# Moving a normalisation of a layered kernel from VectorE to ScalarE, as scale and shift columns made on GpSimd

## The chip, the cores and the metric

One core of a Trainium2 chip runs the whole program. The metric is the device time of one execution in microseconds, the median of several runs. The core's engines work side by side, each through its own list of instructions in order: TensorE (PE, with its weight loads shown as PEld), VectorE (DVE), ScalarE (ACT), GpSimd (POOL), and SyncE (SP), which only issues transfers here. They meet through semaphores: an instruction may wait for a count, and raises one when it ends.

## The reference

A small language-model tower over 4 x 1024 tokens with 256 features: an embedding made from the 16 bits of the token number through three sine layers, a gated causal scan with a SwiGLU part behind it, and a feed-forward with a quantised piecewise-linear GELU. All of it is computed in float32. What the change touches is the second `_layernorm`, the input of the feed-forward:

```python
def _layernorm(x, axis=-1, eps=1e-05):
    m = jnp.mean(x, axis=axis, keepdims=True)
    v = jnp.var(x, axis=axis, keepdims=True)
    return (x - m) / jnp.sqrt(v + eps)

h = _L0_tok_ref(x, ...)
h = h + _L0_attn_ref(_layernorm(h, axis=-1), ...)
h = h + _L0_ffn_ref(_layernorm(h, axis=-1), L0_ffn_w1, L0_ffn_b1, L0_ffn_w2, L0_ffn_b2)
```

## The kernel before

The 4096 tokens are cut into 8 chunks of 512 (`CH`), each held as four tiles of 128 rows by 256 features (`NT = 4`, tokens on the partitions) or, for the matmuls, as two blocks of 128 features by 512 tokens. The program is a software pipeline with three chunks under way. Pass `i` of the loop does, for chunk `i`, the embedding, first normalisation, the gate, value and decay products, the scan and the second normalisation; for chunk `i-1` the SwiGLU products, the third normalisation and the first part of the feed-forward; and for chunk `i-2` the rest of the feed-forward and the store. There are ten passes, 0 to 9: 0, 1, 8 and 9 are written out and lack the parts whose chunk doesn't exist, 2 to 7 are the full ones and run as a loop of two. The order of each engine's list is written by hand; nothing is scheduled by a program.

Products with weights are made from a high and a low part of each operand in a reduced format, three matmuls for one. So a normalised tile goes from `xn` through eight transposes on TensorE (`to_columns`, L443) into two PSUM banks; ScalarE copies these into the high parts (`hi_parts`, L620), and VectorE makes the low parts (`lo_parts`, L807).

The third normalisation lies in the middle of a pass. On each engine, around it, a full pass has this order:

- TensorE: the last two pieces of the SwiGLU output product (L473), 36 matmuls of the gate, value and decay products (L450), the down product of chunk `i-2` for two of four tiles (L484), then a wait for `xn3_rdy` and the eight transposes of the third normalisation (L443), the down product's third tile, a wait for the low parts, the transposes of the scan's result (L579), two blocks of the feed-forward's first product (L450), and the down product's last tile.
- ScalarE: six tanh of the gate, value and decay products, one for every six matmuls (L717), then the high parts of the third normalisation (L620), then the feed-forward's numbers (L732), the squares for the second normalisation (L736) and the GELU grids (L627, L628).
- VectorE: interpolations left over of chunk `i-2`, `h3` from the SwiGLU product (L914), its statistics (`bn_stats` L846, `bn_aggr` L851, which gives `mv3`), gate times value for both blocks (L931), the scan of block 0 (L940), the third normalisation (`third_norm`, four instructions, L879), the scan of block 1 (L940), the low parts (L807), and the end of chunk `i-2` (`final`, L835 and L841).
- GpSimd: the decay of block 0 (`decay`, L345), variance plus epsilon (`pin3`, L385), its power of -1/2 (`rstd3`, L387), the decay of block 1 (L345), on which the scan of block 1 waits.

`mv3`, `pin3` and `rstd3` are small tiles with a few columns; `mv3` holds mean and variance of each of the four row tiles. The two scan waits are on `dec_rdy`, one count for each decay.

Of the kernel before, what the change touches and what calls it, by code (L numbers as in the profile page):

```python
# [27 lines left out]
P = 128  # L28
# [25 lines left out]
def tower(nc, ids, ids_rows, w_sine, w_emb, impulse, vectors, w_gvd, w_gu, w_out, f_w1, f_w2, f_b2,  # L54
# [9 lines left out]
    with ExitStack() as ctx:  # L64
        def sb(name, shape, dt=F32):
            return ctx.enter_context(nc.sbuf_tensor(name, shape, dt))
# [85 lines left out]
        rstd3 = sb("rstd3", [P, NT])  # L152
        carry = sb("carry", [P, KD])
# [58 lines left out]
        ln3_step, ln3_rdy = (stage(n, k) for n, k in (("ln3_step", 1), ("ln3_rdy", 1)))  # L212
# [13 lines left out]
        def apart(eng):  # L226

            eng.nop(nofuse=True)
# [100 lines left out]
        def _(pool):  # L329
# [23 lines left out]
            def body(i, first, pair_):  # L353
# [28 lines left out]
                if active(first, 1):  # L382
                    wait(pool, mv3_rdy, i - 1, 1)
                    apart(pool)
                    nc.gpsimd.tensor_scalar(pin3[:], mv3[:, :, 1], 1.0, LN_EPS, ALU.mult, ALU.add).then_inc(ln3_step[0], 1)  # L385
                    wait(pool, ln3_step, i - 1, 1)
                    nc.gpsimd.tensor_tensor(rstd3[:], pin3[:], expo[:, 0:NT], ALU.pow).then_inc(ln3_rdy[0], 1)  # L387
# [211 lines left out]
        def _(act):  # L599
# [60 lines left out]
            def body(i, first, pair_):  # L660
# [14 lines left out]

                if active(first, 1):
# [48 lines left out]
                if active(first, 1):  # L725
                    hi_parts(i - 1, t4_mm, xtb, t4_hi)
# [23 lines left out]
        def _(dve):  # L750
# [103 lines left out]
            def body(i, first, pair_):  # L854
# [19 lines left out]
                def third_norm(c):  # L874
                    wait(dve, ln3_rdy, c, 1)
                    if active(first, 0):
                        wait(dve, t1_mm, i, KD)
                    for t in range(NT):
                        ins = V.tensor_scalar(xn[:, t], h3[:, 1 - parity, t], mv3[:, t, 0:1], rstd3[:, t:t + 1],  # L879
                                              ALU.subtract, ALU.mult)  # L880
                    ins.then_inc(xn3_rdy[0], 1)

# [52 lines left out]
                for k in range(KD):  # L935
                    if active(first, 0):
                        wait(dve, dec_rdy, i, k + 1)
                        wait(dve, xs_rdy, i, k + 1)
                        start = carry[:, k:k + 1] if parity else 0.0
                        V.tensor_tensor_scan(gate_t[:, k], dec_t[:, k], val_t[:, k], start, ALU.mult, ALU.add).then_inc(scan_rdy[0], 1)  # L940
                    if k == 0 and active(first, 1):
                        third_norm(i - 1)
# [89 lines left out]
```

## Time and profile before

| | us |
|---|---|
| median of 3 runs | 575.74 (573.74 to 575.95) |
| the profiled execution's own time | 574.39 |
| its span in the profile | 572.3 |

| engine | busy us | share of the span |
|---|---|---|
| PE | 516.1 | 90% |
| DVE | 475.3 | 83% |
| ACT | 287.8 | 50% |
| POOL | 164.2 | 29% |

The span is the time between the first and the last instruction of the profile; 2.1 us of the execution lie outside. The busy shares are averages over stages with different limits, so they don't tell which engine is waited for at a given place. For that there is the chain of work that ended last: 38% of the span on PE, 37% on DVE, 17% "issue" (time in which the engine waited for nothing that the profile shows), 4% on ACT and 2% on POOL. Full passes last 60.6 us and 65.4 us in turn (for one, the transposes of the third normalisation begin at 224.49 us, 289.94 us and 350.60 us).

### The profile page before, as it was taken

What the parts mean: (1) busy time and instruction counts of PE and PEld (TensorE: products, weight loads), DVE (VectorE), ACT (ScalarE), POOL (GpSimd) and SP (SyncE); (2) the same over time, 40 slices, a digit from 0 to 9 for tenths busy, and PEclk for the clock granted to TensorE, in tenths of its full rate; (3) what the DMA queues carried; (4) which work ended last, traced back from release to release, by engine and by line L of the source; (5) the groups of instructions that cost most, each with busy time, mean ns of one, the idle gap of its engine ahead of it and who ended that gap; (6) DMA issues with size and microseconds to landing.
All of it is one profiled execution on the core that took longest, in us unless ns stands there. A gap on an engine that the chain in (4) does not pass through costs nothing.

```text
span 572.3 us, 8293 instructions
## 1 busy us (share of the span) xinstructions
PE 516.1 (90%) x2728; PEld 428.7 (75%) x2728; DVE 475.3 (83%) x907; ACT 287.8 (50%) x524; POOL 164.2 (29%) x172
## 2 busy tenths in 40 slices
PE   8966899989899989998899989998999989897985
PEld 4444787668797879876697879777787879686964
DVE  6746856589979999779979998879979997998697
ACT  4955343756345643744446643654456544552271
POOL 0042652125312532223221632235202532132000
PEclk8979999989899999999999999999999999898996
DMA  8400000000001000100001000100010000100011
GB/s 271 144 2 0 0 1 0 1 1 2 1 1 38 1 0 2 37 2 0 0 1 37 0 0 1 37 2 0 0 37 0 0 1 0 38 0 2 0 38 37
DMA packets 7868, 10.46 MB, mean 18 GB/s; under 512 B 733, under 2 KB 6942, under 8 KB 7838
## 3 DMA queue, kind: packets, MB, share of 16 engines
q1 hardware_dynamic: 7838, 10.12, 5.4%
q8 instruction: 11, 0.18, 0.1%
q14 instruction: 19, 0.16, 0.1%
HBM read 5.93 MB, written 4.19 MB: 18 GB/s over the span
## 4 chain that ended last, share of the span: by engine, by line
PE 38%; DVE 37%; issue 17%; ACT 4%; POOL 2%; DMA 1%; DVEq 0%; POOLq 0%; ACTq 0%; SPq 0%
PE bank L450 20%; PE bank L484 8%; DVE arena L823 7%; DVE arena L820 5%; PE bank L473 4%; DVE arena L889 4%; DVE ffn L830 4%; DVE arena L870 2%; PE bank L443 2%; PE bank L430 2%; DVE arena L893 2%; DVE st L846 2%; DVE arena L813 2%; DVE xt_a_lo L807 2%; DVE arena L814 1%
## 5 line engine op out<-in xcount | busy, mean ns | idle before, releaser
L350 POOL TENSOR_TENSOR sw_lo<-arena,sw_hi 128x512 fp32r<-128x512 f32 x40 | 55.3, 1383 | 136.9 <-ACT sw_hi L695 136.9
L450 PE MATMUL bank<-xt_a_hi,wgu_hi 128*128 128x512 f32 x192 | 77.8, 405 | 10.1 <-DVE xt_a_lo L807 5.9
L473 PE MATMUL bank<-wout_hi,sw_hi 128*128 128x256 f32 x192 | 58.5, 305 | 19.8 <-DVE sw_lo L902 11.7
L450 PE MATMUL bank<-xt_a_hi,wgu_lo 128*128 128x512 f32 x192 | 76.3, 398 | 0.0
L450 PE MATMUL bank<-xt_a_lo,wgu_hi 128*128 128x512 f32 x192 | 76.0, 396 | 0.0
L688 ACT ACTIVATE arena<-bank 128x512 f32<-128x512 f32 x48 | 28.6, 597 | 69.9 <-PE bank L450 56.0
L823 DVE TENSOR_TENSOR arena<-arena 128x512 f32<-128x512 f32 x64 | 58.8, 919 | 2.2
L717 ACT ACTIVATE arena<-bank,vecs 128x512 f32<-128x512 f32 x48 | 33.1, 690 | 53.7 <-PE bank L450 53.7
L732 ACT ACTIVATE arena<-bank,vecs 128x512 int16<-128x512 f32 x64 | 42.8, 680 | 32.8 <-PE bank L450 31.9
L825 DVE SCALAR_TENSOR_TENSOR arena<-arena 128x512 f32<-128x512 f32 x64 | 57.0, 891 | 2.2
L627 ACT ACTIVATE arena<-arena 128x512 f32<-128x512 int16 x64 | 40.1, 626 | 37.0 <-DVE arena L814 37.0
L473 PEld LDWEIGHTS bank<-wout_hi,sw_hi 128*128 128x128 f32 x192 | 38.6, 201 | 25.8 <-ACT sw_hi L695 9.2
L473 PE MATMUL bank<-wout_lo,sw_hi 128*128 128x256 f32 x192 | 56.4, 294 | 0.0
L473 PE MATMUL bank<-wout_hi,sw_lo 128*128 128x256 f32 x192 | 56.3, 293 | 0.0
L484 PE MATMUL bank<-wf_hi,ffn 128*128 128x256 f32 x224 | 55.4, 286 | 0.0
L484 PE MATMUL bank<-wf_lo,ffn 128*128 128x256 f32 x224 | 54.8, 284 | 0.0
L450 PEld LDWEIGHTS bank<-xt_a_hi,wgu_hi 128*128 128x128 f32 x192 | 36.9, 192 | 21.5 <-issue 11.3
L450 PE MATMUL bank<-xt_b_hi,wf_hi 128*128 128x512 f32 x128 | 52.0, 407 | 0.8
L450 PE MATMUL bank<-xt_b_hi,wf_lo 128*128 128x512 f32 x128 | 50.0, 391 | 0.0
L450 PE MATMUL bank<-xt_b_lo,wf_hi 128*128 128x512 f32 x128 | 50.0, 390 | 0.0
L820 DVE TENSOR_TENSOR arena<-arena 128x512 f32<-128x512 f32 x64 | 43.8, 684 | 2.3 <-ACT arena L628 2.3
L628 ACT ACTIVATE arena<-arena,quarter 128x512 f32<-128x512 int16 x64 | 45.4, 710 | 0.0
(110 smaller groups left out, 1233.0 us busy)
## 6 DMA issues: line engine op xcount, KB each, us to landing
out<-arena SPq DMA_DIRECT2D x7, 512.0 KB, 2.9
arena<-f_w SPq DMA_DIRECT2D x2, 1024.0 KB, 12.9
arena<-w_gu SPq DMA_DIRECT2D x1, 1536.0 KB, 8.2
arena<-w_gvd SPq DMA_DIRECT2D x1, 768.0 KB, 4.9
arena<-w_out SPq DMA_DIRECT2D x1, 768.0 KB, 9.9
out<-arena SPq DMA_DIRECT2D x2, 256.0 KB, 2.1
arena<-ids SPq DMA_DIRECT2D x2, 128.0 KB, 3.3
arena<-w_sine SPq DMA_DIRECT2D x1, 192.0 KB, 3.4
```

The costliest lines, as they stand in the source:

```text
L350: nc.gpsimd.tensor_tensor(sw_lo[:, f % RA], th[:, f % 2], sw_hi[:, f % RA].bitcast(F32), ALU.subtract).then_inc(sw_lo_rdy[0], 1)
L450: mm = pe.matmul(dst, lhs, rhs, start=n == 0, stop=n == len(terms) - 1)
L473: mm = pe.matmul(dst, lhs[:, a, rows_], rhs[:, f, :], start=f == 0 and n == 0 and t % 2 == 0, stop=f == FS - 1 and n == 2 and t % 2 == 1, ...
L484: mm = pe.matmul(mmb[use % 4][:, t % 2 * D:(t % 2 + 1) * D], ffn[:, b, t * P:(t + 1) * P], wf2[e][:, b, :], start=b == 0 and e == 0, stop= ...
L627: nc.scalar.activation(g[:, 0], seg[:, b % RM], ACT.Gelu, scale=1.0 / QUANT)
L628: nc.scalar.activation(g[:, 1], seg[:, b % RM], ACT.Gelu, scale=1.0 / QUANT, bias=quarter[:]).then_inc(grid_rdy[0], 1)
L688: nc.scalar.activation(th[:, f % 2], mmb[(GU0 + 2 * f) % 4][:], ACT.Tanh, scale=0.5).then_inc(th_rdy[0], 1)
L717: nc.scalar.activation(gvd[:, g, k], mmb[(GVD0 + n) % 4][:], ACT.Tanh, bias=gvd_b[:, g, k:k + 1], scale=1.0 if g == 1 else 0.5).then_inc(g ...
L732: nc.scalar.activation(num[:, b], src, ACT.Identity, bias=f1_b[:, b:b + 1]).then_inc(num_rdy[0], 1)
L820: V.tensor_tensor(g[:, 1], g[:, 1], g[:, 0], ALU.subtract).then_inc(diff_rdy[0], 1)
L823: V.tensor_tensor(g[:, 1], g[:, 1], num[:, b], ALU.mult).then_inc(prod_rdy[0], 1)
L825: V.scalar_tensor_tensor(out=g[:, 0], in0=g[:, 1], scalar=1.0 / SEG, in1=g[:, 0], op0=ALU.mult, op1=ALU.add).then_inc(interp_rdy[0], 1)
```

## The change

`third_norm` leaves VectorE's list and comes to ScalarE's, behind the six tanh and ahead of the high parts. There it is written as scale times input plus shift, with a scale column `rstd3` and a shift column `shift3` that is minus the mean times `rstd3`. GpSimd makes the shift: one instruction more ahead of `pin3` (`nmean3`, minus the mean), and one more behind the power (`shift3`), with a semaphore wait between power and shift. The power waits in addition for the normalisation of the chunk before (`xn3_rdy`, one chunk behind), since ScalarE reads `rstd3` now. The names of the waits stay: ScalarE's four instructions wait for `ln3_rdy`, and raise `xn3_rdy` for TensorE.

```diff
@@ GpSimd, body @@
                     wait(pool, mv3_rdy, i - 1, 1)
                     apart(pool)
+                    nc.gpsimd.tensor_scalar(nmean3[:], mv3[:, :, 0], -1.0, 0.0, ALU.mult, ALU.add)
                     nc.gpsimd.tensor_scalar(pin3[:], mv3[:, :, 1], 1.0, LN_EPS, ALU.mult, ALU.add).then_inc(ln3_step[0], 1)
                     wait(pool, ln3_step, i - 1, 1)
-                    nc.gpsimd.tensor_tensor(rstd3[:], pin3[:], expo[:, 0:NT], ALU.pow).then_inc(ln3_rdy[0], 1)
+                    wait(pool, xn3_rdy, i - 1, 1, behind=1)
+                    apart(pool)
+                    nc.gpsimd.tensor_tensor(rstd3[:], pin3[:], expo[:, 0:NT], ALU.pow).then_inc(ln3_pow[0], 1)
+                    wait(pool, ln3_pow, i - 1, 1)
+                    nc.gpsimd.tensor_tensor(shift3[:], nmean3[:], rstd3[:], ALU.mult).then_inc(ln3_rdy[0], 1)
...
@@ ScalarE, body @@
+                def third_norm(c):
+                    wait(act, ln3_rdy, c, 1)
+                    if active(first, 0):
+                        wait(act, t1_mm, i, KD)
+                    for t in range(NT):
+                        ins = nc.scalar.activation(xn[:, t], h3[:, 1 - parity, t], ACT.Identity, bias=shift3[:, t:t + 1],
+                                                   scale=rstd3[:, t:t + 1])
+                    ins.then_inc(xn3_rdy[0], 1)
...
                 if active(first, 1):
+                    third_norm(i - 1)
                     hi_parts(i - 1, t4_mm, xtb, t4_hi)
@@ VectorE, body @@
-                def third_norm(c):
-                    wait(dve, ln3_rdy, c, 1)
-                    if active(first, 0):
-                        wait(dve, t1_mm, i, KD)
-                    for t in range(NT):
-                        ins = V.tensor_scalar(xn[:, t], h3[:, 1 - parity, t], mv3[:, t, 0:1], rstd3[:, t:t + 1],
-                                              ALU.subtract, ALU.mult)
-                    ins.then_inc(xn3_rdy[0], 1)
...
-                    if k == 0 and active(first, 1):
-                        third_norm(i - 1)
```

GpSimd's list in the middle of a full pass, before: the decay of block 0, the two instructions for `rstd3`, the decay of block 1, then the power for the second normalisation.

```order
L345 TENSOR_SCALAR arena<-arena 128x512 [waits gvd_th]
L385 TENSOR_SCALAR pin<-mv 128x4 [waits mv3_rdy]
L387 TENSOR_TENSOR rstd<-pin,expo 128x4 [waits ln3_step]
L224 REGISTER_ALU
L345 TENSOR_SCALAR arena<-arena 128x512 [waits gvd_th]
L393 TENSOR_SCALAR pin<-ss 128x4 [waits sq_rdy]
```

The same place with the change:

```order
L347 TENSOR_SCALAR arena<-arena 128x512 [waits gvd_th]
L387 TENSOR_SCALAR nmean<-mv 128x4 [waits mv3_rdy]
L388 TENSOR_SCALAR pin<-mv 128x4
L392 TENSOR_TENSOR rstd<-pin,expo 128x4 [waits ln3_step,xn3_rdy]
L394 TENSOR_TENSOR shift<-nmean,rstd 128x4 [waits ln3_pow]
L226 REGISTER_ALU
L347 TENSOR_SCALAR arena<-arena 128x512 [waits gvd_th]
L400 TENSOR_SCALAR pin<-ss 128x4 [waits sq_rdy]
```

Two instructions have joined the run between the statistics (`mv3_rdy`) and the decay of block 1, and the decay stands behind all four.

ScalarE's list at the end of the six tanh in a full pass, before:

```order
L717 ACTIVATE arena<-bank,vecs 128x512 [waits gvd_mm]
L224 REGISTER_ALU
L717 ACTIVATE arena<-bank,vecs 128x512 [waits gvd_mm]
L224 REGISTER_ALU
L620 ACTIVATE xt_b_hi<-bank 128x512 [waits t4_mm] x2
```

The same place with the change:

```order
L733 ACTIVATE arena<-bank,vecs 128x512 [waits gvd_mm]
L226 REGISTER_ALU
L733 ACTIVATE arena<-bank,vecs 128x512 [waits gvd_mm]
L688 ACTIVATE arena<-arena,shift,rstd 128x256 [waits t1_mm,ln3_rdy]
L688 ACTIVATE arena<-arena,shift,rstd 128x256 x3
L226 REGISTER_ALU
L627 ACTIVATE xt_b_hi<-bank 128x512 [waits t4_mm] x2
```

The four instructions of the normalisation stand between the last tanh and the high parts, and each reads two columns, `shift3` and `rstd3`.

VectorE's list around the two scans in a full pass, before (here SCALAR_TENSOR_TENSOR of L940 is the scan):

```order
L940 SCALAR_TENSOR_TENSOR arena<-arena 128x512 [waits xs_rdy,dec_rdy]
L879 TENSOR_SCALAR arena<-arena,mv,rstd 128x256 [waits t1_mm,ln3_rdy]
L879 TENSOR_SCALAR arena<-arena,mv,rstd 128x256 x3
L940 SCALAR_TENSOR_TENSOR arena<-arena 128x512 [waits xs_rdy,dec_rdy]
L949 COPY carry<-arena 128x2 [waits scan_rdy]
```

The same place with the change:

```order
L939 SCALAR_TENSOR_TENSOR arena<-arena 128x512 [waits gvd_th]
L226 REGISTER_ALU
L939 SCALAR_TENSOR_TENSOR arena<-arena 128x512 [waits gvd_th]
L948 SCALAR_TENSOR_TENSOR arena<-arena 128x512 [waits xs_rdy,dec_rdy] x2
L955 COPY carry<-arena 128x2 [waits scan_rdy]
```

The two scans follow each other, and nothing of the third normalisation is left here.

## Rows read from the trace of the kernel before

**Rows 1.** Chain that ended last, pass 4: start us, length us, what

```profile
278.08 8.19 PE bank L450 x36
...
296.50 1.93 PE bank L484 x16
```

**Rows 2.** Timeline, all engines, pass 4: start us, length us, engine, line, operation, [idle before]

```profile
285.59 1.26 DVE L931 SCALAR_TENSOR_TENSOR arena<-arena 128x512 f32<-128x512 f32 x2
285.83 0.47 POOL L385 TENSOR_SCALAR pin<-mv 128x4 f32<-128x4 f32 x1 [2.13 <-DVE mv L851]
...
286.31 0.69 ACT L717 ACTIVATE arena<-bank,vecs 128x512 f32<-128x512 f32 x1 [0.67 <-PE bank L450]
...
286.38 1.33 POOL L387 TENSOR_TENSOR rstd<-pin,expo 128x4 f32<-128x4 f32 x1
...
286.77 1.22 DVE L940 TENSOR_TENSOR_SCAN arena<-arena 128x512 f32<-128x512 f32 x1
...
287.80 0.63 POOL L345 TENSOR_SCALAR arena<-arena 128x512 f32<-128x512 f32 x1
...
287.90 1.63 DVE L879 TENSOR_SCALAR arena<-arena,mv,rstd 128x256 f32<-128x256 f32 x4
...
289.94 0.38 PE L443 MATMUL bank<-ident,arena 128*128 128x128 f32 x2
```

**Rows 3.** Timeline of DVE, end of the same stretch

```profile
298.45 0.70 DVE L835 SCALAR_TENSOR_TENSOR bank<-bank,b2t 128x512 int32<-128x512 f32 x1 [1.97 <-PE bank L484]
```

**Rows 4.** Timeline, all engines, pass 3

```profile
220.88 0.69 DVE L931 SCALAR_TENSOR_TENSOR arena<-arena 128x512 f32<-128x512 f32 x1
...
221.48 1.28 DVE L940 TENSOR_TENSOR_SCAN arena<-arena,carry 128x512 f32<-128x512 f32 x1
...
224.49 0.38 PE L443 MATMUL bank<-ident,arena 128*128 128x128 f32 x2
```

**Rows 5.** Timeline, all engines, pass 2

```profile
160.13 1.22 DVE L940 TENSOR_TENSOR_SCAN arena<-arena 128x512 f32<-128x512 f32 x1
...
161.01 0.76 POOL L345 TENSOR_SCALAR arena<-arena 128x512 f32<-128x512 f32 x1 [1.28 <-ACT arena L717]
...
163.79 0.38 PE L443 MATMUL bank<-ident,arena 128*128 128x128 f32 x2
```

**Rows 6.** Timeline, all engines, pass 8

```profile
533.82 0.19 POOL L385 TENSOR_SCALAR pin<-mv 128x4 f32<-128x4 f32 x1 [9.12 <-DVE mv L851]
534.10 1.02 POOL L387 TENSOR_TENSOR rstd<-pin,expo 128x4 f32<-128x4 f32 x1
535.15 1.38 DVE L879 TENSOR_SCALAR arena<-arena,mv,rstd 128x256 f32<-128x256 f32 x4 [1.49 <-POOL rstd L387]
...
536.59 0.65 PE L443 MATMUL bank<-ident,arena 128*128 128x128 f32 x4 [0.17 <-DVE arena L879]
```

**Rows 7.** Timeline, all engines, pass 1

```profile
96.49 1.28 DVE L940 TENSOR_TENSOR_SCAN arena<-arena,carry 128x512 f32<-128x512 f32 x1
96.52 0.69 ACT L717 ACTIVATE arena<-bank,vecs 128x512 f32<-128x512 f32 x1 [0.67 <-PE bank L450]
...
97.37 0.82 POOL L345 TENSOR_SCALAR arena<-arena 128x512 f32<-128x512 f32 x1 [2.07 <-ACT arena L717]
...
99.36 0.33 PE L443 MATMUL bank<-ident,arena 128*128 128x128 f32 x1 [1.16 <-DVE arena L879]
```

**Rows 8.** Groups of ACT by line and shape: count, busy us, mean ns, idle before

```profile
L628 ACT ACTIVATE arena<-arena,quarter 128x512 f32<-128x512 int16 x64 | 45.4, 710 | 0.0
...
L627 ACT ACTIVATE arena<-arena 128x512 f32<-128x512 int16 x64 | 40.1, 626 | 37.0 <-DVE arena L814 37.0
L717 ACT ACTIVATE arena<-bank,vecs 128x512 f32<-128x512 f32 x48 | 33.1, 690 | 53.7 <-PE bank L450 53.7
...
L673 ACT ACTIVATE arena<-bank,act_s 128x256 f32<-128x256 f32 x32 | 12.5, 480 | 0.0
```

**Rows 9.** Timeline of ACT, pass 0

```profile
25.27 1.19 ACT L673 ACTIVATE arena<-bank,act_s 128x256 f32<-128x256 f32 x3
```

More of the change, by code:

```diff
@@ L152, in tower @@
         rstd3 = sb("rstd3", [P, NT])
+        nmean3 = sb("nmean3", [P, NT])
+        shift3 = sb("shift3", [P, NT])
         carry = sb("carry", [P, KD])
@@ L211, in tower @@
             ("r2_rdy", 1), ("hx_rdy", 1)))
-        ln3_step, ln3_rdy = (stage(n, k) for n, k in (("ln3_step", 1), ("ln3_rdy", 1)))
+        ln3_step, ln3_pow, ln3_rdy = (stage(n, 1) for n in ("ln3_step", "ln3_pow", "ln3_rdy"))
         stored = stage("stored", 16)
```

## The prediction

> **What bounds the kernel now.** I read the chain of work that ended last first, and in it the stretch of pass 4 from the gate, value and decay products to the last tile of the down product. From 278.08 us to 298.43 us every row of it is TensorE's: the first and the last are in [rows 1], and five rows lie between them, all PE, with no gap. So whatever the third normalisation does here, it costs nothing as long as TensorE finds its result ready, and it costs its full lateness if not. When the stretch ends, VectorE is the one that waits: it has idled 1.97 us for the down product's last tile [rows 3]. From there the chain runs over VectorE to the next pass.
>
> Next I read the timeline of all engines in that stretch. VectorE's four instructions run from 287.90 to 289.53 us, and TensorE's transposes start at 289.94 us, with no wait [rows 2]. The slack is 0.41 us. In pass 3 the transposes start at 224.49 us [rows 4]; passes 5 and 7 repeat pass 3, and pass 6 repeats pass 4, to within 0.02 us. Only in passes 1 and 8 does TensorE wait for the normalisation, 1.16 us and 0.17 us [rows 6, 7].
>
> What stands ahead of the normalisation is GpSimd: `pin3` from 285.83 us and the power until 287.71 us [rows 2]. Both are longer than where VectorE is idle: 0.47 us and 1.33 us here, against 0.19 us and 1.02 us in pass 8 [rows 2, 6]. The reason can be read from the ends. The power lasts 0.31 us too long and so seems to have begun in earnest at 286.69 us, which is 0.16 us ahead of the end of VectorE's second gate-times-value (286.85 us) [rows 2]. The decay that starts under a scan does the same: 0.82 us instead of 0.63 us, so it began in earnest at 97.56 us, 0.21 us ahead of the scan's end at 97.77 us; and 0.76 us instead of 0.63 us in pass 2, at 161.14 us, 0.21 us ahead of 161.35 us [rows 2, 5, 7]. So a GpSimd instruction that comes up while VectorE works on two operands of 512 elements is held until about 0.20 us ahead of that one's recorded end. Once it has begun, the power is not held any more: the scan from 286.77 us ran beside it and neither grew.
>
> The Trainium skill says the same in "SBUF — State Buffer" (Who interferes with whom): a VectorE instruction with two SBUF inputs and a GpSimd instruction that reads SBUF exclude each other, and the later one blocks for the whole of the other. The trace shows a release 0.16 to 0.21 us earlier than "the whole"; by the rule to the letter, five passes would lose 0.2 us more each, 1.0 us on the sum below.
>
> **Part by part.** *VectorE loses* four instructions, 1.63 us a pass [rows 2], 13 us over eight passes. In the full passes this is worth nothing: they lay between the scans under TensorE's stretch, and VectorE waits 1.97 us for TensorE at its end anyway [rows 3].
>
> *ScalarE gains* four instructions of 128x256 that read two columns. No row shows one. An SBUF input with no column costs 0.626 us at 512 elements and one column adds 0.084 us (0.710 against 0.626); 256 elements fewer take off 0.21 us (0.690 against 0.480, both with one column) [rows 8]. That gives 0.626 - 0.210 + 2 x 0.084 = 0.584 us for one. Three in a row of the 0.480 us kind last 1.19 us, so a new one starts every 0.355 us, an overlap of 0.125 us [rows 8, 9]. Four of ours then last 3 x (0.584 - 0.125) + 0.584 = 1.96 us. The cheap end is four of the one-column kind, 3 x 0.355 + 0.480 = 1.55 us; I take 1.96, since its terms are of the same source and count of columns. In the full passes ScalarE is free: the sixth tanh ends at 287.00 us and only the high parts, which need the transposes, come behind [rows 2].
>
> The Trainium skill's price in "ScalarE: Activation LUTs" (What ACT_TABLE_LOAD costs) is 186 ns + 0.833 ns an element + 93 ns for each column, with 93 ns overlap: four would last 2.06 us by it. That would add 0.1 us in each of six passes, 0.6 us to the sum.
>
> *GpSimd gains* two instructions and, above all, a later start of the power. In pass 4: `nmean3` takes the place of `pin3`, 285.83 to 286.30 us. `pin3` comes up 0.08 us later, at 286.38 us, as the power did, and is held by the second gate-times-value until 286.65 us, so it ends at 286.84 us. The power comes up at 286.92 us, and by then the scan has run since 286.77 us and holds it until 287.99 - 0.20 = 287.79 us. This is the term that matters: before, the power slipped in just ahead of the scan. It ends at 288.81 us (1.02 us), the shift runs from 288.89 to 289.08 us (0.19 us, the shortest small instruction, since VectorE idles then), ScalarE starts 0.03 us later (as VectorE does behind the power in pass 8, [rows 6]) and ends at 291.07 us, and TensorE 0.06 us later (536.53 to 536.59, [rows 6]), at 291.13 us instead of 289.94 us: **1.19 us late**. Bounds for the shift are 0.19 us and, if something holds it, 0.47 us as `pin3`.
>
> *Pass 3 and its like:* the scan ends at 222.76 us and releases at 222.56 us; power to 223.58, shift to 223.85, ScalarE from 223.88 to 225.84, TensorE at 225.90 instead of 224.49 us [rows 4]: **1.41 us late**.
>
> *Pass 2:* TensorE comes at 163.79 us. Even a shift held under the scan until 161.15 us would end at 161.34 us and ScalarE at 163.33 us [rows 5]: nothing lost.
>
> *Pass 8:* nothing is held. `nmean3` 533.82 to 534.01, `pin3` from 534.10, power from 534.38 to 535.40, shift 535.48 to 535.67, ScalarE 535.70 to 537.66, TensorE 537.72 instead of 536.59 us [rows 6]: **1.13 us late**, all on the chain.
>
> *Pass 1:* the columns are ready (GpSimd idled 2.07 us ahead of the decay of block 1, more than the 0.55 us that the two new instructions take with nothing in their way), and the sixth tanh ends at 97.21 us. ScalarE runs from 97.09 us, with the overlap, to 99.05 us, TensorE starts at 99.11 instead of 99.36 us [rows 7]: **0.25 us early**.
>
> *The decay of block 1* stands behind the shift: in pass 4 it ends at 289.16 + 0.63 = 289.79 us, the scan of block 1 (1.21 us) at about 291.0 us. Its reader, the second set of transposes, comes about 1.9 us behind the first ones' end, near 294 us: hidden. The added wait of the power for the chunk before has been met a pass earlier: nothing.
>
> *Sum:* 3 x 1.41 (passes 3, 5, 7) + 2 x 1.19 (4, 6) + 1.13 - 0.25 = 4.23 + 2.38 + 0.88 = **7.5 us**. Nothing gives it back: all that follows in the stretch stands behind the transposes on TensorE, and VectorE only waits longer at its end.
>
> **Rivals.** *A: the scan doesn't hold the power* (it is enough that `pin3` is over 0.15 us sooner, or that the scan starts behind it). Then in pass 4 the power runs from 286.92 to 287.94, ScalarE from 288.24 to 290.20, TensorE 290.26: 0.32 us late; in pass 3, where the second gate-times-value releases at 221.37 [rows 4], 224.98: 0.49 us. Sum 3 x 0.49 + 2 x 0.32 + 1.13 - 0.25 = 3.0 us. For it: the margin is 0.15 us. Against: the four held instructions above.
>
> *B: A, and the four cost 1.55 us.* Passes 3 and 4: 0.08 and 0; pass 8: 0.72; pass 1: 0.66 early. Sum 0.3 us, no change.
>
> *C: faster.* If in the full passes VectorE set the end of the stretch, its 1.63 us would come back in each of six, 9.8 us. It decides as soon as VectorE is late for the down product's last tile. Against: the 1.97 us of idle there [rows 3], and nothing in the stretch but TensorE in the chain [rows 1].
>
> *D: more than forecast.* If the shift is held as well (0.28 us) and the release comes at the scan's full end (0.20 us), five passes lose 0.48 us more: 7.5 + 2.4 = 9.9 us.
>
> **The numbers.** The sum is made against the profiled execution, 574.39 us: 581.9 us. That run lies 1.35 us below the median of the three, inside their spread; I set the forecast between the two, 574.39 + 0.7 + 7.5 = 582.6 us. With the cheap four (1.55 us) the forecast's mechanism gives 7.5 - 6 x 0.41 - 0.41 = 4.6 us, with D 9.9 us. Chances: forecast 0.60, A 0.17, B 0.10, C 0.04, D 0.09. The range takes in A at the low end, 574.4 + 3.0 = 577.4, and D at the upper, 575.7 + 9.9 = 585.6: 577.0 to 586.0 us. A measurement of this kernel tells 0.5%, 2.9 us, from no change. A lies on that line and is halved; so slower is 0.60 + 0.09 + 0.08 = 0.77, same 0.19, faster 0.04.
>
> **What would show it.** In the profile after: the power (L392) at about 1.9 us instead of 1.33 in passes 3 to 7, ending 0.20 us before the scan's end plus 1.02; the four activations at 0.58 us each, ending some 2.0 us behind the shift; TensorE's transposes with a wait of 1.2 to 1.4 us put down to ScalarE in passes 3 to 8, and VectorE's wait at the end of the stretch longer by the same. Passes 1 and 2 no later than before. Wrong would be: transposes without a wait, a power of 1.0 us, or a VectorE that no longer waits at the end of the stretch.

## The result, and the profile after

| | before | changed |
|---|---|---|
| median, us | 575.46 (573.74 to 576.74, 6 runs) | 580.62 (579.88 to 581.79, 6 runs) |
| the profiled execution, us | 574.39 | 580.64 |
| its span, us | 572.3 | 578.9 |

The ratio is 1.0096, with a 95% interval of 1.0075 to 1.0117: the change costs 5.2 us of the median, 6.6 us of the span between the two profiles. Slower was forecast, at 582.6 us in a range of 577.0 to 586.0 us. Here and below the medians are of all runs, and the ratios of fast runs alone: an execution more than 1.5% above the fastest of the same kernel counts as slow.

First the page of the changed kernel: busy time, share of the span, instructions.

```profile
PE 518.7 (90%) x2728; PEld 431.2 (74%) x2728; DVE 464.0 (80%) x875; ACT 304.2 (53%) x556; POOL 171.3 (30%) x188
```

VectorE lost 11.3 us of work and ScalarE gained 16.4 us. The engine that was relieved is the one that fills 37% of the chain, and the time went up all the same. The stretch of pass 4 shows why. This is the timeline there, columns as in [rows 2], here and below without ScalarE's tanh and TensorE's products (start us, length us, engine, line, operation, idle before and what ended it):

```profile
285.51 0.38 DVE L868 BATCH_NORM_AGGREGATE mv<-st 128x2 f32<-128x6 f32 x4
285.81 1.26 DVE L939 SCALAR_TENSOR_TENSOR arena<-arena 128x512 f32<-128x512 f32 x2
286.05 0.47 POOL L387 TENSOR_SCALAR nmean<-mv 128x4 f32<-128x4 f32 x1 [2.12 <-DVE mv L868]
286.58 0.54 POOL L388 TENSOR_SCALAR pin<-mv 128x4 f32<-128x4 f32 x1
286.99 1.21 DVE L948 TENSOR_TENSOR_SCAN arena<-arena 128x512 f32<-128x512 f32 x1
287.29 1.71 POOL L392 TENSOR_TENSOR rstd<-pin,expo 128x4 f32<-128x4 f32 x1 [0.17 <-POOL pin L388]
289.08 0.20 POOL L394 TENSOR_TENSOR shift<-nmean,rstd 128x4 f32<-128x4 f32 x1
289.31 2.08 ACT L688 ACTIVATE arena<-arena,shift,rstd 128x256 f32<-128x256 f32 x4 [2.09 <-POOL shift L394]
289.36 0.63 POOL L347 TENSOR_SCALAR arena<-arena 128x512 f32<-128x512 f32 x1
290.02 1.22 DVE L948 TENSOR_TENSOR_SCAN arena<-arena 128x512 f32<-128x512 f32 x1 [1.82 <-POOL arena L347]
...
291.44 0.77 PE L450 MATMUL bank<-ident,arena 128*128 128x128 f32 x5 [1.12 <-ACT arena L688]
```

The power (L392) comes up 0.30 us after the scan of block 0 has begun, lasts 1.71 us instead of 1.33 us, and ends at 289.00 us, 1.0 us behind the point 0.20 us ahead of the scan's end. ScalarE had idled 2.09 us for the shift, and TensorE then waits 1.12 us for ScalarE where it waited for nothing before. VectorE, without the normalisation, idles 1.82 us between its scans, for GpSimd's decay. Its freed time became a wait. It waits again for ScalarE's high parts, 1.32 us ahead of the low parts (0.33 us in the kernel before), so its wait for the down product at the end of the stretch is no longer than it was [rows 3]:

```profile
300.02 0.70 DVE L852 SCALAR_TENSOR_TENSOR bank<-bank,b2t 128x512 int32<-128x512 f32 x1 [1.97 <-PE bank L491]
```

The chain of work that ended last, one line a piece in order of time (start us, length us, what; pieces under 0.2 us left out), now leaves TensorE in this stretch and goes over GpSimd and ScalarE:

```profile
284.00 1.42 DVE st L863 x4
285.67 0.23 DVE mv L868 x2
286.05 0.47 POOL nmean L387
286.58 0.55 POOL pin L388
287.29 1.71 POOL rstd L392
289.08 0.21 POOL shift L394
289.36 0.46 issue
289.82 1.58 ACT arena L688 x3
291.44 1.09 PE bank L450 x8
```

To see where all of the 6.6 us are, I took two marks in every pass: the low part of the last SwiGLU piece on VectorE (L902 before, L910 after, ahead of the stretch), and the second normalisation on VectorE (L976, L982, behind it).

| from the mark ahead to the mark behind, us | pass 2 | 3 | 4 | 5 | 6 | 7 |
|---|---|---|---|---|---|---|
| before | 28.88 | 27.42 | 27.36 | 27.41 | 27.35 | 27.42 |
| after | 28.87 | 29.07 | 28.70 | 29.01 | 28.75 | 29.09 |

| from the mark behind to the next pass's mark ahead, us | 2 to 3 | 3 to 4 | 4 to 5 | 5 to 6 | 6 to 7 | 7 to 8 |
|---|---|---|---|---|---|---|
| before | 33.27 | 38.09 | 33.25 | 37.94 | 33.28 | 35.14 |
| after | 33.24 | 37.10 | 33.24 | 37.21 | 33.26 | 35.03 |

The stretch with the normalisation costs 7.7 us more over passes 3 to 7 and nothing in pass 2. The rest of the passes gives 1.9 us back, nearly all of it behind passes 3 and 5. From the mark ahead in pass 8 to the end it is 1.2 us more, and up to the mark ahead in pass 2 it is 0.4 us less: 7.7 - 1.9 + 1.2 - 0.4 = 6.6 us.

One thing in the first table is not what it seems. In passes 5 and 6 of the changed kernel's profile TensorE doesn't wait for the normalisation at all. Its products ahead of it are slower instead, as the granted clock shows in these stretches (stretch, length; each engine's busy us; granted clock, 1.00 being 2.4 GHz; transfers):

```profile
210.50:225.60 15.10, 13.69 (x80) 12.09 (x80) 12.66 (x24) 6.34 (x11) 4.25 (x6) 1.00 0.01 2
276.60:291.40 14.80, 13.72 (x80) 12.09 (x80) 12.60 (x25) 6.42 (x11) 4.17 (x6) 1.00 0.00 0
338.50:353.70 15.20, 15.06 (x80) 13.30 (x81) 12.87 (x24) 6.46 (x11) 4.04 (x6) 0.89 0.00 1
404.80:419.80 15.00, 15.00 (x81) 13.53 (x82) 12.69 (x25) 6.37 (x11) 4.01 (x6) 0.89 0.00 0
466.80:482.00 15.20, 13.70 (x81) 12.10 (x81) 12.72 (x24) 6.39 (x11) 4.24 (x6) 1.00 0.00 1
```

Passes 3, 4 and 7 (first, second and last row) run at full clock and idle 1.1 to 1.5 us; passes 5 and 6 run part of the stretch at 1.2 GHz, are busy to the last and need the same 15 us. The chain of pass 5 has the SwiGLU pieces and the 36 matmuls at

```profile
338.64 2.02 PE bank L480 x12
340.66 9.42 PE bank L457 x36
```

that is 9.42 us for the 36 instead of 8.19 us [rows 1]. The hold of the power is gone in these two passes as well: ScalarE's tanh follow the slower products, so the scan, which needs them, comes about 2.0 us behind the statistics instead of 1.1 us, and the power is through by then. Pass 5:

```profile
349.18 1.01 POOL L392 TENSOR_TENSOR rstd<-pin,expo 128x4 f32<-128x4 f32 x1 [0.17 <-POOL pin L388]
...
350.09 1.28 DVE L948 TENSOR_TENSOR_SCAN arena<-arena,carry 128x512 f32<-128x512 f32 x1
350.27 1.10 POOL L394 TENSOR_TENSOR shift<-nmean,rstd 128x4 f32<-128x4 f32 x1
```

Here the scan holds the shift, and TensorE comes so late that this costs nothing.

Pass 2 belongs to this group in both kernels: the granted clock is 0.89 over its stretch before and after the change. In the kernel before it is 28.88 us long, 1.5 us more than passes 3 to 7 at full clock, without any change; in the changed kernel it is 28.87 us. A pass pays for the slower clock or for the late normalisation, not for both.

### The profile page after: what moved, and what is told of

Same layout as the page of the kernel before. It is cut to its first block, busy times and chain, and to the rows that moved or that the text cites. A ratio compares the mean times of both kernels' runs of the same rounds, so it can differ in the third digit from the quotient of the medians.

```text
span 578.9 us, 8317 instructions
## 1 busy us (share of the span) xinstructions
PE 518.7 (90%) x2728; PEld 431.2 (74%) x2728; DVE 464.0 (80%) x875; ACT 304.2 (53%) x556; POOL 171.3 (30%) x188
## 4 chain that ended last, share of the span: by engine, by line
DVE 40%; PE 32%; issue 17%; ACT 6%; POOL 4%; DMA 1%; DVEq 0%; ACTq 0%; POOLq 0%; SPq 0%
PE bank L457 17%; DVE arena L840 7%; PE bank L491 6%; DVE arena L837 5%; DVE arena L897 4%; PE bank L480 4%; DVE ffn L847 4%; DVE st L863 2%; DVE arena L887 2%; DVE xt_a_lo L824 2%; PE bank L450 2%; ACT arena L688 2%; DVE arena L842 2%; DVE arena L831 2%; DVE arena L901 1%
## 5 line engine op out<-in xcount | busy, mean ns | idle before, releaser
L749 ACT ACTIVATE arena<-bank,vecs 128x512 int16<-128x512 f32 x64 | 42.8, 680 | 32.9 <-PE bank L457 32.8
L842 DVE SCALAR_TENSOR_TENSOR arena<-arena 128x512 f32<-128x512 f32 x64 | 57.2, 893 | 2.2
```

The costliest lines, as they stand in the source:

```text
L749: nc.scalar.activation(num[:, b], src, ACT.Identity, bias=f1_b[:, b:b + 1]).then_inc(num_rdy[0], 1)
L842: V.scalar_tensor_tensor(out=g[:, 0], in0=g[:, 1], scalar=1.0 / SEG, in1=g[:, 0], op0=ALU.mult, op1=ALU.add).then_inc(interp_rdy[0], 1)
```

## The experiments

The theory: the two instructions ahead of and behind the variance put GpSimd's power behind the start of VectorE's scan, which holds it, and TensorE waits for what comes of it. Its rival: the length of ScalarE's four activations, or the move by itself. All ratios are to runs of the kernel before on the same chip, with their 95% intervals.

### The minus of the mean behind the power

```diff
                     apart(pool)
-                    nc.gpsimd.tensor_scalar(nmean3[:], mv3[:, :, 0], -1.0, 0.0, ALU.mult, ALU.add)
                     nc.gpsimd.tensor_scalar(pin3[:], mv3[:, :, 1], 1.0, LN_EPS, ALU.mult, ALU.add).then_inc(ln3_step[0], 1)
...
-                    nc.gpsimd.tensor_tensor(rstd3[:], pin3[:], expo[:, 0:NT], ALU.pow).then_inc(ln3_pow[0], 1)
+                    nc.gpsimd.tensor_tensor(rstd3[:], pin3[:], expo[:, 0:NT], ALU.pow)
+                    nc.gpsimd.tensor_scalar(nmean3[:], mv3[:, :, 0], -1.0, 0.0, ALU.mult, ALU.add).then_inc(ln3_pow[0], 1)
```

> The changed kernel with one instruction moved: the minus of the mean stands behind the power instead of ahead of the variance, so the power comes up some 0.5 us earlier, before VectorE's scan of block 0 begins, as in the kernel before. Theory 1 (the scan holds the power, and the two instructions ahead of it push it behind the scan's start): the power ends at about the same distance from the statistics as before (2.04 us) instead of 3.2 us; TensorE's transposes in passes 3, 4, 7 are 0.6 to 0.7 us late instead of 1.1 to 1.5 us; about 578 us against 580.6. Rival (the lateness is the length of the four activations alone): no gain, 580.6 us.

Measured: 576.1 us against 574.2 us, ratio 1.0037 (1.0010 to 1.0065). One instruction moved behind the power takes most of the loss away. The timeline of pass 4 of this kernel, columns as above:

```profile
285.73 0.47 POOL L387 TENSOR_SCALAR pin<-mv 128x4 f32<-128x4 f32 x1 [2.12 <-DVE mv L868]
286.38 1.24 POOL L391 TENSOR_TENSOR rstd<-pin,expo 128x4 f32<-128x4 f32 x1 [0.17 <-POOL pin L387]
286.67 1.22 DVE L948 TENSOR_TENSOR_SCAN arena<-arena 128x512 f32<-128x512 f32 x1
287.60 0.28 POOL L392 TENSOR_SCALAR nmean<-mv 128x4 f32<-128x4 f32 x1
287.95 0.20 POOL L394 TENSOR_TENSOR shift<-nmean,rstd 128x4 f32<-128x4 f32 x1
288.19 2.08 ACT L688 ACTIVATE arena<-arena,shift,rstd 128x256 f32<-128x256 f32 x4 [1.29 <-POOL shift L394]
...
290.32 0.44 PE L450 MATMUL bank<-ident,arena 128*128 128x128 f32 x2 [0.32 <-ACT arena L688]
```

The power is up ahead of the scan and ends 2.05 us behind the statistics, as in the kernel before, against 3.11 us in the changed one. What TensorE still waits is 0.32 us here, 0.34 us in pass 6, and 0.61 to 0.64 us in passes 3, 5 and 7. What is left in front of it are the minus of the mean and the shift, which put ScalarE's start 0.57 us behind the power's end, and four activations that last 0.45 us longer than VectorE's four. Together they are worth about 2 us of the median, not 5. The profiled execution is the fastest of the twelve (573.97 us), and in passes 3 to 7 the clock is never lowered in this stretch.

### The scan waits for the power

```diff
                         wait(dve, xs_rdy, i, k + 1)
+                        if k == 0 and active(first, 1):
+                            wait(dve, ln3_pow, i - 1, 1)
```

> The changed kernel with one wait more: VectorE's scan of block 0 waits until the power is done, so no work of VectorE with two operands can hold the power but the second gate-times-value. The GpSimd instructions and their order are those of the changed kernel. Theory 1 (the scan holds the power): the power lasts 1.0 to 1.3 us in every pass instead of 1.7 to 1.8, ends some 2.4 us behind the statistics instead of 3.2, TensorE's wait in the passes at full clock falls from 1.1 to 1.5 us to 0.4 to 0.8 us; the scans come later but ahead of their reader; 577 to 578.5 us against 580.6. Rival (the two added instructions and their gaps are long by themselves): the power ends where it did and the time is 581 us or more, since the scan starts later.

Measured: 577.9 us against 575.6 us, ratio 1.0035 (1.0011 to 1.0059). VectorE was made to wait more, and the program became faster than the changed kernel. GpSimd's list is untouched here, so its own length is not the cause. Pass 4:

```profile
288.59 1.01 POOL L392 TENSOR_TENSOR rstd<-pin,expo 128x4 f32<-128x4 f32 x1 [0.17 <-POOL pin L388]
...
289.73 1.23 DVE L950 TENSOR_TENSOR_SCAN arena<-arena 128x512 f32<-128x512 f32 x1 [1.37 <-POOL rstd L392]
289.91 2.08 ACT L688 ACTIVATE arena<-arena,shift,rstd 128x256 f32<-128x256 f32 x4 [1.40 <-POOL shift L394]
289.96 1.42 POOL L347 TENSOR_SCALAR arena<-arena 128x512 f32<-128x512 f32 x1
```

The power takes 1.01 us, as on an idle VectorE, and TensorE's wait is 0.43 us here and 0.67 to 0.68 us in passes 3 and 5 (passes 6 and 7 run at the lower clock and have none). Now it is GpSimd's decay (L347) that comes up under the scan and takes 1.42 us instead of 0.63 us: the hold has moved to where nobody on the chain waits for it.

### GpSimd's part of the change alone

The kernel before, with the normalisation on VectorE, and GpSimd's two instructions and added wait.

```diff
+                    nc.gpsimd.tensor_scalar(nmean3[:], mv3[:, :, 0], -1.0, 0.0, ALU.mult, ALU.add)
                     nc.gpsimd.tensor_scalar(pin3[:], mv3[:, :, 1], 1.0, LN_EPS, ALU.mult, ALU.add).then_inc(ln3_step[0], 1)
                     wait(pool, ln3_step, i - 1, 1)
-                    nc.gpsimd.tensor_tensor(rstd3[:], pin3[:], expo[:, 0:NT], ALU.pow).then_inc(ln3_rdy[0], 1)
+                    wait(pool, xn3_rdy, i - 1, 1, behind=1)
+                    apart(pool)
+                    nc.gpsimd.tensor_tensor(rstd3[:], pin3[:], expo[:, 0:NT], ALU.pow).then_inc(ln3_pow[0], 1)
+                    wait(pool, ln3_pow, i - 1, 1)
+                    nc.gpsimd.tensor_tensor(shift3[:], nmean3[:], rstd3[:], ALU.mult).then_inc(ln3_rdy[0], 1)
```

> The kernel before with GpSimd's part of the change alone: minus of the mean, power with its added wait, shift; the normalisation stays on VectorE between the scans and waits for the shift. Theory 1: the power is held by the scan as in the changed kernel, VectorE's four instructions begin at about 3.4 us behind the statistics instead of 2.2, and TensorE waits 0.8 to 1.1 us in passes 3 to 7 and 0.6 in pass 8: 580 to 581 us. Rival (the length of the activations is the cause): 576 us.

Measured: 581.9 us, ratio 1.0136 (1.0095 to 1.0176), somewhat above what was expected. Nothing has moved to ScalarE, and the whole loss is there. TensorE waits 0.86 us in pass 2, 1.07 us in pass 3, 1.05 us in pass 5 and 1.15 us in pass 8; passes 4, 6 and 7 run at the lower clock and are as long without a wait. In pass 3 VectorE idles for the shift, and its four instructions begin 1.13 us behind the scan's end:

```profile
222.56 1.28 DVE L947 TENSOR_TENSOR_SCAN arena<-arena,carry 128x512 f32<-128x512 f32 x1
224.97 1.79 DVE L886 TENSOR_SCALAR arena<-arena,mv,rstd 128x256 f32<-128x256 f32 x4 [1.13 <-POOL shift L394]
```

### ScalarE's part alone

The activations read the mean itself in place of the shift; GpSimd computes neither minus mean nor shift.

```diff
-                    nc.gpsimd.tensor_scalar(nmean3[:], mv3[:, :, 0], -1.0, 0.0, ALU.mult, ALU.add)
...
-                    wait(pool, ln3_pow, i - 1, 1)
-                    nc.gpsimd.tensor_tensor(shift3[:], nmean3[:], rstd3[:], ALU.mult).then_inc(ln3_rdy[0], 1)
...
-                        ins = nc.scalar.activation(xn[:, t], h3[:, 1 - parity, t], ACT.Identity, bias=shift3[:, t:t + 1],
+                        ins = nc.scalar.activation(xn[:, t], h3[:, 1 - parity, t], ACT.Identity, bias=mv3[:, t, 0:1],
```

> The changed kernel without the two small instructions on GpSimd: ScalarE's four activations read the mean itself in place of the shift, so the output lacks the right mean term; everything else as in the changed kernel. Theory 1: the power slips in ahead of the scan as before; the activations end at about the time when TensorE comes (0 to 0.1 us late in passes 3 to 7, 0.7 us in pass 8): 575 to 576.5 us. Rival (the move to ScalarE costs by itself): 578 us or more.

Measured: 573.1 us, ratio 0.9974 (0.9936 to 1.0011): no loss, and no gain that can be told from none. The profile is of a slower execution, 578.1 us. In it TensorE waits 1.23 us in pass 8 (0.17 us before) and at most 0.04 us in the full passes. Pass 3:

```profile
223.45 1.25 POOL L391 TENSOR_TENSOR rstd<-pin,expo 128x4 f32<-128x4 f32 x1 [0.17 <-POOL pin L387]
223.74 1.28 DVE L945 TENSOR_TENSOR_SCAN arena<-arena,carry 128x512 f32<-128x512 f32 x1
224.73 2.08 ACT L685 ACTIVATE arena<-arena,mv,rstd 128x256 f32<-128x256 f32 x4 [1.00 <-POOL rstd L391]
```

The four activations are as long as in the changed kernel. So the change's loss is GpSimd's two small instructions, about 0.2 us each when nothing is in their way, and not the move to ScalarE.

### The normalisation shared

Tiles 0 and 1 stay on VectorE between the scans, 2 and 3 go to ScalarE, with the minus of the mean behind the power.

```diff
...
+                def third_norm(c):
+                    wait(dve, ln3_pow, c, 1)
...
+                    for t in range(0, 2):
+                        ins = V.tensor_scalar(xn[:, t], h3[:, 1 - parity, t], mv3[:, t, 0:1], rstd3[:, t:t + 1],
+                                              ALU.subtract, ALU.mult)
...
-                    for t in range(NT):
+                    for t in range(2, NT):
                         ins = nc.scalar.activation(xn[:, t], h3[:, 1 - parity, t], ACT.Identity, bias=shift3[:, t:t + 1],
```

> The third normalisation shared: tiles 0 and 1 on VectorE between the scans as before, tiles 2 and 3 on ScalarE behind the six tanh, and GpSimd's order as in the run with the minus of the mean behind the power. ScalarE's two last 1.1 us instead of 2.1 and end ahead of TensorE in passes 3 to 7. Theory 1: no wait of TensorE in the full passes, so no lateness; 574 to 575.5 us, no gain over the kernel before either, since VectorE is not the bound there. Rival: a gain of 1 % or more from VectorE's relief.

Measured: 574.0 us, ratio 0.9991 (0.9966 to 1.0016). TensorE waits in no full pass, and the time is that of the kernel before: no gain from VectorE's relief can be told in this place, whoever takes the work.

### The same move where VectorE is on the chain

The kernel before, with the *first* normalisation of passes 1 to 7 moved instead (four instructions of 1.8 to 2.4 us together). GpSimd makes its shift behind the power of that normalisation, which already had the minus of the mean.

```diff
+                    wait(pool, xn_rdy, i, 1, behind=1)
+                    apart(pool)
                     nc.gpsimd.tensor_tensor(scales[:], pin[:], expo[:, 0:2 * NT], ALU.pow).then_inc(ln1_rdy[0], 1)
+                    wait(pool, ln1_rdy, i, 1)
+                    nc.gpsimd.tensor_tensor(shift1[:], nmean[:], scales[:, NT:], ALU.mult).then_inc(ln1_sh[0], 1)
...
+                        if f == 3 and active(first, 0):
+                            wait(act, ln1_sh, i, 1)
+                            wait(act, t3_mm, i, KD, behind=1)
+                            for t in range(NT):
+                                ins = nc.scalar.activation(xn[:, t], h[:, t], ACT.Identity, bias=shift1[:, t:t + 1],
+                                                           scale=scales[:, NT + t:NT + t + 1])
+                            ins.then_inc(xn_rdy[0], 1)
...
-                        if f == 2 and active(first, 0):
-                            first_norm()
```

> The kernel before with the same move made on the first normalisation instead (passes 1 to 7): ScalarE's four activations behind the fourth tanh of the SwiGLU part, shift by GpSimd; the third normalisation stays on VectorE. There VectorE is the engine of the chain: its four instructions last 1.8 to 2.4 us a pass, and ScalarE idles about 2.0 us at the new place (pass 4). Theory 1 (a move pays where the engine relieved is on the chain): 7 passes at 1 to 2 us each, 561 to 568 us. Rival (ScalarE's 2.1 us come onto the chain in place of VectorE's, since the next high part and tanh stand behind them): 573 to 578 us.

Measured: 569.9 us against 575.6 us, ratio 0.9915 (0.9889 to 0.9940): faster than both kernels, though less than expected. In the kernel before, VectorE's four lie on the chain that ended last, in pass 4 as

```profile
260.70 2.36 DVE arena L870 x4
```

The four on ScalarE in pass 4, and the high part behind them:

```profile
258.93 2.07 ACT L702 ACTIVATE arena<-arena,shift,scales 128x256 f32<-128x256 f32 x4
260.89 0.62 ACT L708 ACTIVATE sw_hi<-arena 128x512 fp32r<-128x512 f32 x1
```

From the mark behind to the next mark ahead it is 36.1 us and 35.9 us behind passes 3 and 5 (38.1 and 37.9 before) and 32.9 us behind passes 2, 4 and 6 (33.3 before). Of the 2.0 us that came off behind passes 3 and 5, where the way begins with a jump of the loop, only about half is the move's: the wait of VectorE that the next section is about, 0.99 us and 0.91 us ahead of L846 in the kernel before, is gone here too, since VectorE's list is four instructions shorter. What is left, 1.0 to 1.1 us there and 0.4 us in the others, is less than the 1.8 to 2.4 us that VectorE's four last, so something else is nearly as late. Over passes 1 to 7 the ways are 5.4 us shorter in all, and an estimate from these waits puts 3.5 us of it down to the move and 1.9 us to the vanished wait.

### What gives 1.9 us back

In the kernel before, VectorE idled before the statistics of the first normalisation in passes 4 and 6, at the start of the loop's body, for something that the profile doesn't show. The waits of VectorE on "issue" before (engine, line; what was waited for; us in total, times, longest):

```profile
DVE arena L889 <- issue: 4.6, 2, 2.3
DVE st L846 <- issue: 1.9, 2, 1.0
```

In the changed kernel the second line is gone. I tried to bring it back by making VectorE's list as long as before.

```diff
                         V.tensor_tensor_scan(gate_t[:, k], dec_t[:, k], val_t[:, k], start, ALU.mult, ALU.add).then_inc(scan_rdy[0], 1)
+                    if k == 0 and active(first, 1):
+                        for _ in range(NT):
+                            apart(dve)
```

> The changed kernel with four empty instructions in VectorE's list where its four instructions of the normalisation stood, so that its list is about as long as before the change; VectorE waits there anyway. In the profile of the changed kernel the full passes with even number give back 0.7 to 1.0 us at their start, where the statistics no longer wait for a time that nothing in the profile explains (0.99 us and 0.91 us before). Theory 2 (it is the length of VectorE's list behind the loop's jump): the wait of 0.9 to 1.0 us is back in passes 4 and 6, and the time is 1.5 to 2 us above the changed kernel's, 582.3 us. Rival (it is the later arrival of TensorE that hides the wait): no change, 580.6 us.

Measured: 583.8 us, ratio 1.0142 (1.0119 to 1.0165), but no such wait in passes 4 and 6. The time came above the expected 582.3 us, and the mechanism that was to bring it did not show. Then with four real instructions of one column in the same place, and the changed kernel beside it on the same chip:

```diff
...
+                        for t in range(NT):
+                            V.tensor_scalar(pad[:, t:t + 1], expo[:, t:t + 1], 1.0, 0.0, ALU.mult, ALU.add)
```

> As the run with four empty instructions on VectorE, but with four real ones of one column each (128x1) between the scans, where VectorE waits for GpSimd's decay. Theory 2 (the 0.9 to 1.0 us in front of the statistics in passes 4 and 6 comes and goes with the number of executed instructions in VectorE's list): the wait is back there, and the time is 1.5 to 2 us above the changed kernel on the same chip. Rival (it belongs to something else in the layout of the program): no wait, within 1 us of the changed kernel.

> The changed kernel beside the run before it, on the same chip: 580.6 us, no wait in front of the statistics in passes 4 and 6, and a third profile for which of passes 3 to 7 have the lower granted clock.

The wait is back with the real ones, 1.04 us and 0.86 us:

```profile
253.65 1.40 DVE L864 BATCH_NORM_STATS2 st<-arena 128x6 f32<-128x256 f32 x4 [1.04 <-issue]
...
382.52 1.41 DVE L864 BATCH_NORM_STATS2 st<-arena 128x6 f32<-128x256 f32 x4 [0.86 <-issue]
```

and the way behind passes 3 and 5 takes 38.1 us and 37.9 us again, as before the change. The wait stands too in the profiles of the two other kernels that kept all or half of the third normalisation on VectorE (1.06 and 0.88 us with four instructions, 0.73 and 0.70 us with two), and in none of the others, whose lists are four instructions shorter (with the first normalisation moved, too). So its size follows the number of real instructions in VectorE's list; why empty ones don't count, and what VectorE waits for there, the profiles don't tell. The expected 1.5 to 2 us in the total did not come, and the sign was the other one: 580.5 us (ratio 1.0115, 1.0073 to 1.0156) against 582.7 us for the changed kernel beside it (1.0140, 1.0098 to 1.0182), so the padded kernel was 2.1 us the faster. Executions of one kernel differ by more than that, so the 1.9 us is a difference between profiles, in its place, and not shown as one of medians.

### The changed kernel once more

> The changed kernel once more, for a second profile: whether the drop of TensorE's granted clock to half in passes 5 and 6 (0.89 over the stretch from the SwiGLU product's end to the transposes, 1.00 in the profile before) belongs to the change or to the one execution. If to the change, the same passes show it again; if to the execution, other passes or none. Time 580.6 us.

Measured: 580.6 us, ratio 1.0114 (1.0079 to 1.0150). In its profile the passes with a lowered clock and no wait of TensorE are 4 and 5, in the profile of the changed kernel in the section above again 4 and 5, in the first one 5 and 6. Two of five in each, but not always the same ones. Pass 2, which had the lowered clock and no wait in the first profile, runs at full clock here and TensorE waits in it:

```profile
164.75 1.09 PE L450 MATMUL bank<-ident,arena 128*128 128x128 f32 x8 [1.13 <-ACT arena L688]
```

In this stretch of passes 3 to 7, the profiles of the other kernels have the lowered clock in none (the kernel before, the minus of the mean behind the power, the first normalisation moved), one (ScalarE's part alone), two (the scan that waits, the empty instructions, the shared normalisation) or three (GpSimd's part alone, the real instructions). All those in which TensorE waits over 0.7 us in a full pass have two or three, but the shared normalisation, which has no late pass, has two as well. Whether a late normalisation makes the drops more frequent stays open.

## Why the prediction was right, and where it was off

- **TensorE bounds the stretch, and any lateness counts in full: right.** The chain there was all TensorE, and in passes 3, 4 and 7 it now runs over GpSimd and ScalarE. The stretch is 1.34 to 1.67 us longer in each of passes 3 to 7. One sign given for it did not show: VectorE's wait at the end of the stretch stayed 1.97 us, since VectorE is late there too and idles earlier.
- **The scan holds the power: right in the passes at full clock, and the term that decides.** From the statistics' end to the power's end 3.14 us was worked out for pass 4 and 3.20 us for pass 3; the profile has 3.11 and 3.20. In passes 5 and 6 the power lasts 1.01 us, and the scan doesn't hold it. Two runs that put the power ahead of the scan, by moving one GpSimd instruction and by making the scan wait, took most of the loss away, and GpSimd's part alone brought all of it. Rival A (no hold) is out. So is rival D: in passes 3, 4 and 7 the shift lasts 0.20 us, not held, and in pass 4 the power ends 0.80 us behind the scan's end, so with its 1.02 us it began about 0.22 us ahead of it, and not at the scan's full end.
- **ScalarE's four at 1.96 us: mis-sized by 0.12 us.** Each is 0.590 us in the mean, nearly as worked out (0.584), but they start 0.497 us apart, since 2.08 = 3 x 0.497 + 0.590. The overlap is 0.09 us and not the 0.125 us read from the three of [rows 9]. Rival B's 1.55 us is out as well. The estimate of 2.06 us by the Trainium skill's price in "ScalarE: Activation LUTs" (What ACT_TABLE_LOAD costs) was nearer: the trace agrees with 93 ns for each column and 93 ns of overlap.
- **TensorE's lateness, counted from the statistics: 1.19 us (even passes) and 1.41 us (odd) were worked out, 1.28 us in pass 4 and 1.53 us in pass 3 measured** (5.55 us instead of 4.27, and 5.64 instead of 4.11, from the statistics' end to the first transpose). The 0.1 us too little is ScalarE's overlap.
- **Pass 8: 1.13 us worked out, 1.31 us measured** from the statistics' end (4.24 instead of 2.93 us). Of the 0.18 us, 0.12 us is ScalarE's four again. The rest is the empty instruction ahead of the power, which was left out: GpSimd idles 0.17 us between `pin3` and power, where 0.09 us was taken, and that only shows where nothing holds the power anyway. **Pass 2: nothing, right in this profile, and by luck:** the shift was held (1.20 us) and still in time, because TensorE came late by its lower clock. The prediction took that lateness from the trace of the kernel before as if it belonged to the pass. In the second profile of the changed kernel the pass is at full clock, and TensorE waits 1.13 us. **Pass 1: 0.25 us early, 0.26 us measured,** though 0.12 us of it had come about before that place, and the rest is what the sum's 0.25 us becomes with ScalarE's four at 2.08 us, 0.13 us.
- **"Nothing gives it back": this step failed.** In the profiles, 1.7 us came back behind passes 3 and 5, by the vanished wait of VectorE behind the loop's jump. The row of it was in the trace (0.99 us ahead of L846 in pass 4). The four instructions on VectorE had been taken as worth nothing because nothing waited for them, but that wait comes and goes with their number. With this the span grew by 6.6 us where 7.5 was worked out, and the median by 5.2 us.
- **What was not in the sum at all: the granted clock.** Of the five passes for which a wait of TensorE was forecast, only three showed it. The other two were as long, by a lower clock. The sum came out since the two costs replace each other and are nearly equal here, about 1.5 us each. To that extent the number is luck: for passes 5 and 6 the prediction's path didn't carry the loss in this profile.
- **Rival C (VectorE's relief pays): out here,** by the shared normalisation and ScalarE's part alone, both of which relieve VectorE at no cost and gain nothing that can be told. It holds for the first normalisation, where the chain is VectorE's, by an estimated 3.5 us of the 5.7 us measured.

## What to carry to other kernels

Two 0.2 us instructions on GpSimd cost 5 us here, because they moved a third one from just ahead of a long two-operand instruction of VectorE to just behind its start; when GpSimd's list is made longer, look at what VectorE has running at the moment when each later GpSimd instruction comes up. Keep what isn't needed yet (here the minus of the mean) behind the instruction that others wait for. And before work is moved off the busiest engine, look who is waited for in that very stretch: the same edit lost 1% where TensorE was on the chain and VectorE idle, and won 0.9% where VectorE was on it (about a third of that by the vanished wait, by the estimate above). Last, look at the granted clock of each pass before its slack is read: pass 2 had 1.5 us of slack only because its products ran slower in that execution.

## What the runs showed that I had not expected

Where two engines come to the shared place within hundredths of a microsecond, which of them is held can differ from one execution to the next, and it can cost over 1 us. In pass 7 of the changed kernel, two executions. The first (timeline, VectorE and GpSimd):

```profile
456.98 1.30 POOL L352 TENSOR_TENSOR sw_lo<-arena,sw_hi 128x512 fp32r<-128x512 f32 x1 [2.32 <-ACT sw_hi L711]
457.02 1.54 DVE L847 TENSOR_SCALAR ffn<-arena 128x512 fp32r<-128x512 f32 x1
```

and the second:

```profile
458.81 1.61 POOL L352 TENSOR_TENSOR sw_lo<-arena,sw_hi 128x512 fp32r<-128x512 f32 x1 [2.32 <-ACT sw_hi L711]
458.84 0.42 DVE L847 TENSOR_SCALAR ffn<-arena 128x512 fp32r<-128x512 f32 x1
```

By their recorded starts GpSimd is first in both, by 0.04 and 0.03 us. In the first VectorE's instruction, with one SBUF input, takes 1.54 us instead of 0.42; in the second it is GpSimd's that takes 0.31 us more. So the recorded starts don't tell who is held. In the first execution VectorE is held once more in that pass (L842, 1.70 us instead of 0.69 us), in the second it is not, and the way from pass 6's mark behind to pass 7's mark ahead is 33.3 us in the one and 30.9 us in the other. The runs of the kernel before on one chip spread from 569.1 to 579.2 us; swings of this kind, 1 us and more each, could account for such a spread, but this is not shown: they were seen in the changed kernel only, and the number of passes at the lower clock differs between executions too. The Trainium skill, in "SBUF — State Buffer" (Who interferes with whom), names two kinds of VectorE instruction that contend with GpSimd: those with two inputs in SBUF, and one-input instructions such as `tensor_scalar` in a two-port mode. The holds shown here agree with the first kind (the scans, L842). The held `tensor_scalar` agrees with the second if it ran in that mode: 0.42 us for 512 elements, against 0.69 us for the two-input instructions, is in favour of it.
